# Two attention layers and two feed-forward layers on 8 cores: PV sums of two head groups in one bank, argmax by comparisons, expert results in two parts, and another order of the side pieces

### What does this kernel compute?

```python
x = x + attention0(layernorm(x))     # 16 heads of 8 features, softmax(q k^T / sqrt(8)) v, projection, bias
x = x + moe(layernorm(x))            # below
x = x + attention1(layernorm(x))
x = x + fp4_ffn(layernorm(x))        # silu(gate) * up, 352 hidden features

def moe(x):                          # N = 8 * 512 tokens of all sequences, E = 8 experts, C = N // E
    probs = softmax(x @ Wr + br)
    gate, idx = max(probs), argmax(probs)
    mask = one_hot(idx)
    pos = (cumsum(mask, axis=0) * mask)          # a token's place in its expert's queue
    mask = mask * (pos < C)                      # later tokens than C get nothing
    expert_in = einsum('nd,nec->ecd', x, dispatch)   # dispatch = gate * one_hot(idx) * one_hot(pos)
    h = relu(expert_in @ W1 + b1)
    eo = h @ W2 + b2
    return einsum('ecd,nec->nd', eo, gate * one_hot(idx) * one_hot(pos))
```

### What was edited?

- The PV sums of two groups of four heads (8 features each and the sum of probabilities) accumulate in one bank, by a window of 32 columns into a wider array of v; VectorE transposes, inverts and scales once for two groups. The pieces "o", "osum" and "oscale" stand twice in a unit where they stood four times.
- The argmax is made of a maximum, a comparison, a product with 8 - e and another maximum, over all four token blocks at once, in place of four MAX8 and four FIND_INDEX8.
- An expert result of 128 tokens ("y", "gated") is made in two parts of four experts each; the second is added to the first.
- The negated maxima go into `qkx` by two DMAs a group where four did it; a fourth part of zeros is carried along.
- The pieces that prepare and route a unit have other steps (PREPARE_BESIDE, ROUTE_BESIDE), as have the experts' pieces. The row loads of groups 2 and 3 stand inside the unit that uses them. The routed xT has a tile of its own. VectorE reads the projection and the logits two steps after TensorE's piece.

Lines of context and a few small edits (names of semaphores, keys of tables) are left out.

```diff
--- before.py
+++ after.py
@@ -37,6 +38,11 @@
...
 SQUARE = 32
+WITH = 2
@@ -55,22 +61,35 @@
...
 START = [n * U for n in range(CORES)] + [(CORES + 3) * U]
-ATTENTION = [(at + 16 * g, (kind, g)) for g in range(G) for at, kind in (
-    (15, "negsplit"), (19, "neg"), (44, "o"), (46, "osum"), (48, "oscale"))] + [(98, ("oback",)), (100, ("proj",))]
+ATTENTION = [(at + 16 * g, (kind, g)) for g in range(G) for at, kind in ((15, "negsplit"), (19, "neg"))]
+ATTENTION += [(at + 16 * (WITH * f + WITH - 1), (kind, f)) for f in range(G // WITH) for at, kind in (
+    (44, "o"), (46, "osum"), (48, "oscale"))] + [(98, ("oback",)), (100, ("proj",))]
...
 ] + [(-33 + 7 * g, ("rows", g)) for g in range(G)]
+PREPARE_BESIDE = [
+    (-66, ("load",)), (-60, ("stats", 0)), (-58, ("ln", 0)), (-44, ("xT", 0)), (-36, ("q",)), (-32, ("qsplit",)),
+    (-32, ("k",)), (-27, ("ksplit",)), (-14, ("xb",)), (-4, ("v",)),
+    (-21, ("rows", 0)), (-9, ("rows", 1)), (7, ("rows", 2)), (21, ("rows", 3)),
+]
 ROUTE = [(102, ("stats", 2)), (104, ("ln", 2)), (113, ("xT", 2)), (117, ("logits",)), (119, ("top",)),
-         (121, ("argmax",)), (123, ("tally",))]
-EXPERTS = [(122, ("gate",)), (124, ("maskT",)), (124, ("xg",)), (128, ("xgT",))]
-EXPERTS += [(U * (2 + e // 4) + (6, 26, 43, 57)[e % 4], ("h", e)) for e in range(E)]
-YSTEP = (U * 4 + 6, U * 4 + 43, (LAST - 1) * U + 101, (LAST - 1) * U + 101)
-EXPERTS += [(YSTEP[t], ("y", t)) for t in range(NT)]
-EXPERTS += [(YSTEP[t] + (13 if t > 1 else 1), ("gated", t)) for t in range(NT)]
+         (121, ("equal",)), (123, ("rank",)), (125, ("argmax",)), (127, ("tally",))]
+ROUTE_BESIDE = [(102, ("stats", 2)), (112, ("ln", 2)), (120, ("xT", 2)), (132, ("logits",)), (135, ("top",)),
+                (138, ("equal",)), (140, ("rank",)), (142, ("argmax",)), (144, ("tally",))]
+EXPERTS = [(128, ("gate",)), (130, ("maskT",)), (130, ("xg",)), (134, ("xgT",))]
+EXPERTS += [(U * (2 + e // 4) + (12, 24, 44, 52)[e % 4], ("h", e)) for e in range(E)]
+YSTEP = {(t, a): U * 4 + (12, 24, 44, 52)[2 * t + a] if t < 2 else (LAST - 1) * U + 101
+         for t in range(NT) for a in range(2)}
+EXPERTS += [(at, ("y", *n)) for n, at in YSTEP.items()]
+EXPERTS += [(at + (13 if n[0] > 1 else 3), ("gated", *n)) for n, at in YSTEP.items()]
@@ -112,8 +131,10 @@
...
     if unit == OWN + 1:
-        return sorted([(-START[unit] - 32, ("load",))] + ATTENTION + PREPARE[1:] + ROUTE, key=lambda s: s[0])
-    return (ATTENTION + (PREPARE_LAST + GATED if unit == LAST else PREPARE + ROUTE)
+        return sorted([(-START[unit] - 32, ("load",))] + ATTENTION + PREPARE_BESIDE[1:] + ROUTE_BESIDE,
+                      key=lambda s: s[0])
+    return (ATTENTION + (PREPARE_LAST + GATED if unit == LAST else PREPARE if unit == OWN else PREPARE_BESIDE)
+            + ([] if unit == LAST else ROUTE if unit in (OWN, LAST - 1) else ROUTE_BESIDE)
@@ -197,6 +218,15 @@
...
     return (unit * U + u) // PAIR % S_RING
+def vector_reads_at(step):
+    def late(at, piece):
+        return piece[0] in ("proj", "logits") and tile_at(at, 0) is not None
+    return ([(step - 2, piece, unit) for piece, unit in AT_STEP.get(step - 2, []) if late(step - 2, piece)]
+            + [(step, piece, unit) for piece, unit in AT_STEP[step] if not late(step, piece)])
@@ -300,16 +330,17 @@
...
         qx, kx = ([rows[:, :, j, :] for rows in qkx] for j in range(2))
-        vx = [sb(f"vx{s}", [P, NT, H, 32]) for s in range(2)]
+        vx_wide = [sb(f"vx{s}", [P, DH * (WITH - 1) + NT * H * SQUARE]) for s in range(2)]
+        vx = [wide[:, DH * (WITH - 1):].rearrange("p (t h j) -> p t h j", t=NT, j=SQUARE) for wide in vx_wide]
...
         negparts = sb("negparts", [P, P], BF16)
-        negparts_by_part = negparts[:, 0:HG * 3 * NT].rearrange("p (a h n t) -> p n a h t", a=2, h=2, n=3)
-        negT = sb("negT", [HG * 3 * NT, P], BF16)
+        negparts_by_part = negparts[:, 0:HG * 4 * NT].rearrange("p (h a n t) -> p n a h t", a=2, h=2, n=4)
+        negT = sb("negT", [HG * 4 * NT, P], BF16)
         pv_turned = sb("pv_turned", [P, T // SQUARE, SQUARE])
-        rsum = sb("rsum", [P, T // SQUARE])
+        rsum = sb("rsum", [P, T // SQUARE, WITH])
@@ -331,11 +362,15 @@
...
         xT = sb("xT", [P, T])
+        xT_routed = sb("xT_routed", [P, T])
         logit = sb("logit", [P, NT, E])
-        top = sb("top", [P, NT, 8])
-        where = sb("where", [P, NT, 8], U32)
+        behind = sb("behind", [P, NT, E])
+        top = sb("top", [P, NT])
+        equal = sb("equal", [P, NT, E])
+        rank = sb("rank", [P, NT, E])
+        first = sb("first", [P, NT])
@@ -455,6 +492,15 @@
...
             return w.rearrange("k (d g b a) -> k g a d b", g=G, b=2, a=2)[:, g]
+        def window(slot, kt, h):
+            at = DH * (WITH - 1) + SQUARE * (H * kt + h) - DH * (h // HG % WITH)
+            return vx_wide[slot][:, at:at + SQUARE]
+        def ones_of(slot):
+            return [vx[slot][:, :, HG * g:HG * (g + 1), at:at + 1]
+                    for g in range(G) for at in [WITH * DH + g % WITH - DH * (g % WITH)]]
@@ -643,12 +689,9 @@
                         wait_copied(sp, piece, unit)
-                        for a in range(2):
-                            first = ROWS * a + NEG
-                            for h in range(2):
-                                at = 3 * NT * (2 * a + h)
-                                sp.dma_start(qx[slot][first:first + 8 * 3:8, 2 * g + h, :],
-                                             negT[at:at + 3 * NT, :]).then_inc(neg_rows[2 * a + h], 16)
+                        for h in range(2):
+                            of_heads = slice(32 * h, 32 * (h + 1))
+                            sp.dma_start(qx[slot][NEG::16, 2 * g + h, :], negT[of_heads, :]).then_inc(neg_rows[h], 16)
@@ -671,9 +714,11 @@
...
                 for n in range(2):
-                    gp.memset(vx[n][:], 0.0)
+                    gp.memset(vx_wide[n][:], 0.0)
                     pool.drain()
-                    gp.memset(vx[n][:, :, :, DH:DH + 1], 1.0).then_inc(rows_fixed, 1)
+                    for ones in ones_of(n):
+                        last = gp.memset(ones, 1.0)
+                    last.then_inc(rows_fixed, 1)
@@ -933,15 +977,16 @@
...
                             wait_copied(pe, ("v",), unit)
-                        if kt == 0 and upto("o", unit, g) > 1:
-                            pe.wait_ge(pv_read, upto("o", unit, g) - 1)
+                        if kt == 0 and g % WITH == 0 and upto("o", unit, g // WITH) > 1:
+                            pe.wait_ge(pv_read, upto("o", unit, g // WITH) - 1)
...
                     for hh in range(HG):
-                        last = te.matmul(ps_pv[32 * hh:32 * (hh + 1), cols], vx[unit % 2][:, kt, HG * g + hh, :],
-                                         prob[:, b % P_RING, hh, cols], start=(kt == cols.start == 0),
-                                         stop=(kt == NT - 1 and cols.stop == T))
+                        last = te.matmul(ps_pv[SQUARE * hh:SQUARE * (hh + 1), cols],
+                                         window(unit % 2, kt, HG * g + hh), prob[:, b % P_RING, hh, cols],
+                                         start=(g % WITH == kt == cols.start == 0),
+                                         stop=(g % WITH == WITH - 1 and kt == NT - 1 and cols.stop == T))
@@ -1026,12 +1071,14 @@
...
                     if kind == "y":
-                        t = piece[1]
-                        for e in range(E):
-                            te.matmul(ps[:, 0:D], hT[:, e, P * t:P * (t + 1)], w2_sb[:, e, :], start=(e == 0),
-                                      stop=False)
-                        te.matmul(ps[:, 0:D], chosenT[:, P * t:P * (t + 1)], b2_sb[:], start=False, stop=True)\
-                          .then_inc(ps_filled, 1)
+                        t, a = piece[1:]
+                        tokens = slice(P * t, P * (t + 1))
+                        if a == 0:
+                            te.matmul(ps[:, 0:D], chosenT[:, tokens], b2_sb[:], start=True, stop=False)
+                        for e in range(4 * a, 4 * a + 4):
+                            last = te.matmul(ps[:, 0:D], hT[:, e, tokens], w2_sb[:, e, :], start=(a == 1 and e == 4),
+                                             stop=(e == 4 * a + 3))
+                        last.then_inc(ps_filled, 1)
@@ -1113,7 +1160,7 @@
...
                                      ALU.max, negate=True).then_inc(max_done, 1)
-                for piece, unit in AT_STEP[step]:
+                for at, piece, unit in vector_reads_at(step):
@@ -1142,27 +1189,29 @@
...
                     if kind == "o":
-                        g = piece[1]
-                        dve.wait_ge(block_done, upto("block", unit, NT * g + NT - 1))
-                        if upto("o", unit, g) > 1:
-                            dve.wait_ge(o_scaled, upto("o", unit, g) - 1)
+                        f = piece[1]
+                        dve.wait_ge(block_done, upto("block", unit, NT * WITH * (f + 1) - 1))
```

(88 more changed lines are left out.)

### What does the profiler show before the change?

How to read it: one execution, slowest core, us unless ns; L and a number is a source line. 1 busy time by engine, 2 the same in 40 slices (tenths; PEclk the granted TensorE clock), 3 DMA queues, 4 the chain that set the end, 5 groups by cost and what they waited for, 6 DMA issues and landing times.

```text
span 586.0 us, 9941 instructions; the slowest of 8 cores (578.1 to 586.0 us)
## 1 busy us (share of the span) xinstructions
PE 477.9 (82%) x3133; PEld 149.9 (26%) x3133; DVE 462.2 (79%) x772; ACT 352.3 (60%) x690; POOL 180.8 (31%) x319
## 2 busy tenths in 40 slices
PE   5988689889898989997888789888889854788686
PEld 2322122222222222323212212221222620112233
DVE  6687598898889889895989898999992557892476
ACT  2126478678778868774777668677778120578111
POOL 7162036315332630443054226300215230000013
PEclk8999899899999999997999889999998995699998
DMA  1324300320121023011211310320000004000000
GB/s 36 86 48 130 76 24 14 69 58 3 30 65 45 3 65 74 2 31 44 65 40 34 67 40 2 73 47 4 1 3 3 1 13 92 13 3 2 1 1 18
DMA packets 24914, 20.85 MB, mean 36 GB/s; under 512 B 7512, under 2 KB 22432, under 8 KB 24864
## 3 DMA queue, kind: packets, MB, share of 16 engines
q1 hardware_dynamic: 24864, 20.23, 14.9%
HBM read 4.43 MB, written 0.26 MB: 8 GB/s over the span
## 4 chain that ended last, share of the span: by engine, by line
PE 41%; SPq 17%; DVE 15%; issue 11%; ACT 6%; DMA 6%; POOLq 3%; POOL 1%; DVEq 0%; ACTq 0%
PE ps_pv L942 15%; SPq L636 9%; PE ps_ring L922 9%; DVE negmax L1114 8%; SPq L650 5%; ACT prob L770 5%; DMA qkx<-negT 5%; PE ps_s L926 3%; PE ps_ring L983 3%; PE ps_pv L864 2%; PE ps_ring L858 2%; POOLq L506 1%; DVE pv_turned L1152 1%; PE ps_ring L1024 1%; SPq L639 1%
## 5 line engine op out<-in xcount | busy, mean ns | idle before, releaser
L1114 DVE TENSOR_REDUCE negmax<-ps_s 128x2 f32<-128x1024 f32 x288 | 343.2, 1208 | 50.2 <-PE ps_s L926 48.0
L770 ACT ACTIVATE prob<-ps_ring 128x512 f32<-128x512 f32 x576 | 304.9, 599 | 102.4 <-PE ps_ring L922 99.9
L922 PE MATMUL ps_ring<-qkx 64*128 64x512 bf16 x576 | 180.0, 393 | 52.4 <-DMA qkx<-negT 28.3
L926 PE MATMUL ps_s<-qkx 64*128 64x512 bf16 x576 | 179.1, 402 | 15.3 <-DMA qkx<-zeros 8.1
L942 PE MATMUL ps_pv<-prob,vx 128*32 128x512 f32 (+1 forms) x1264 | 162.3, 587 | 9.9 <-ACT prob L770 4.7
L922 PEld LDWEIGHTS ps_ring<-qkx 64*128 64x128 bf16 x576 | 39.7, 94 | 222.1 <-issue 99.1
L481 POOL TENSOR_TENSOR negparts<-negmax,one 128x16 bf16<-128x16 f32 x36 | 7.8, 216 | 201.6 <-DVE negmax L1114 201.6
L864 PE MATMUL ps_pv<-zeros,identb 128*128 128x512 bf16 x168 | 45.3, 404 | 12.3 <-POOL identb L668 2.6
L1152 DVE STREAM_TRANSPOSE pv_turned<-ps_pv 128x512 f32<-128x512 f32 x36 | 25.5, 709 | 28.7 <-PE ps_pv L942 28.7
L926 PEld LDWEIGHTS ps_s<-qkx 64*128 64x128 bf16 x576 | 36.8, 94 | 26.9 <-DVE negmax L1114 13.8
L942 PEld LDWEIGHTS ps_pv<-prob,vx 128*32 128x32 f32 x1264 | 26.2, 110 | 65.8 <-issue 36.9
(11 more groups left out here) (197 smaller groups left out, 396.2 us busy)
## 6 DMA issues: line engine op xcount, KB each, us to landing
qkx<-parts SPq DMA_DIRECT2D x216, 64.0 KB, 2.0
qkx<-negT SPq DMA_DIRECT2D x144, 3.0 KB
x_before<-in_x SPq DMA_DIRECT2D x8, 256.0 KB, 3.0
w_sb<-in_w SPq DMA_DIRECT2D x2, 512.0 KB
qkx<-zeros SPq DMA_DIRECT2D x28, 32.0 KB, 1.9
out<-prob SPq DMA_DIRECT2D x2, 128.0 KB, 1.7
raw<-in_wd SPq DMA_DIRECT2D x1, 176.0 KB, 2.4
wv<-in_wv SPq DMA_DIRECT2D x2, 64.0 KB, 3.1
```

The source lines that it names most:

```text
L770: sc.activation(prob[:, b % P_RING, hh, :], ps_side[bank], ACT.Exp).then_inc(copied[bank], 1)
L922: te.matmul(ps_side[bank], kx[slot][rows, h2, P * kt:P * (kt + 1)], qx[slot][rows, h2, :], start=True, stop=True).then_inc(filled[bank], 1)
L926: last = te.matmul(out, q, k, start=True, stop=True)
L1114: ve.tensor_reduce(negmax[:, unit % 2, u + 1 - PAIR:u + 1], ps_s[pair_place(unit, u)][:], X, ALU.max, negate=True).then_inc(max_done, 1)
```

### What were the times without the change?

| | us |
|---|---|
| median of 3 runs | 585.18 (584.16 to 585.58) |
| the profiled execution: its own time | 587.76 |
| its span, slowest core (all cores 578.1 to 586.0) | 586.0 |
| PE (TensorE) busy | 477.9 (82%) |
| DVE (VectorE) busy | 462.2 (79%) |
| ACT (ScalarE) busy | 352.3 (60%) |
| POOL (GpSimd) busy | 180.8 (31%) |

### What was predicted before the run?

The prediction took TensorE to set the pace, with only about 4.8 us idle a unit to win. About 1.9 us a unit over seven full units is 13 us; 585.2 less 13 gives 572 us, range 561 to 582.

### What happened to the run time?

The changed kernel takes 553.3 us, median of 4 runs (552.15 to 554.46); beside it the kernel before took 584.67 us (583.03 to 585.58).

What follows compares the result with a forecast made beforehand.

Steps and rivals of the forecast that it cites:

- 1 to 1.5 us a unit from the rows of maxima.: TensorE's waits ahead of the turned scores: two issues of negated-maxima rows instead of four, fewer row loads ahead; 1 to 1.5 us a unit.
- The direction: Whole kernel: faster by over 0.3% at 0.84, within 0.3% at 0.07, slower by over 0.3% at 0.09.
- about 1 us a unit and not 3: VectorE's work: fewer transposes and reciprocals, shorter index search, estimated 3 us a unit less, most of it not on the path.
- TensorE sets the pace, so only its idle time of about 4.8 us a unit is to be had.: TensorE, the fuller engine in two 55 us stretches: its matmuls stay, so only about 4.8 us idle a unit can be won.
- said to keep nearly all its time: First unit, like the last one and the serial ending: keeps nearly all of its time.
- 0.5 to 0.8 us a unit where long pieces fall beside VectorE's extra work.: Score pairs: VectorE is earlier as long TensorE pieces fall beside its extra work, not on other pairs; 0.5 to 0.8 us a unit.
- The feared stall: Two row loads inside their unit, products read two steps later from three banks: 1 us a unit each, giving about 590 us.

### Why was the prediction wrong in size?

The main cause of the measured outcome: before, TensorE waited for the rows of negated maxima, and now it does not. The waits on the slowest core of before, as the profile names them (us in all, times, longest):

```profile
PE ps_ring L922 <- DMA qkx<-negT: 28.3, 24, 5.2
```

The profile does not name all of them. Counted by the landing of the rows in the trace (TensorE idle until at most 0.25 us after the rows that a group's first turned scores need), it is 32.1 us in 28 waits, and 25.2 to 32.1 us over the eight cores. Sending the rows by two DMAs in place of four, with their layout and nothing else changed, left 3.9 us of that (put down to "issue" or to VectorE by the profile) and took the kernel from 584.75 to 564.37 us: 20.4 of the 31 us. The rest is taken apart only in part. The new steps of the other pieces shorten units 2 and 3 by 2.5 to 2.9 us each at full clock, and moving four of TensorE's long pieces by one pair of score tiles in the changed kernel cost 14.0 us. The bank shared by two groups is worth 4 to 5 us on cores whose clock does not fall. What each gives by itself does not add up to the whole, since they overlap: all new steps alone gave 24 us (561.88), because they also clear the queue ahead of the maxima. They do not make the two DMAs needless: with the old four left in, 13.3 us of waits for the rows remained.

Point by point:

- **"1 to 1.5 us a unit from the rows of maxima."** This is the step that failed. The prediction's own rows had 5.0 us of this wait in 110 us, about 2.5 us a unit, and the whole span has hardly more (28.3 us over nine units, 3.1 a unit). So the wait was seen, and only half of it was credited, for seven of nine units. Two DMAs were said to save the issue time of two, 1.5 us, and that was counted about once a unit; but a unit sends four groups of rows, and each can gain it. The rows that the first heads need landed 3.3 us after the first issue with four DMAs, as these heads wait for the third of them, and 1.7 us with two, as they wait for the first. An estimate from the 28 waits of before: 1.6 us off each, or the whole of a shorter one, is 25.7 us. Measured by the landing they fell by 28.2 us, with the row loads still ahead of them, and the time by 20.4.
- **The direction** (faster, by TensorE's waits and not by VectorE's lighter work) was right in the main. Undoing the shared bank alone left 554.41 us, not to be told from 553.3, though VectorE then does 36 transposes again. But a fall of the clock in the changed kernel hides a part: cores with a mean clock of 0.975 took 543.5 to 545.2 us with the shared bank and 547.9 to 549.6 us without. VectorE's busy time fell by 9.0 us, about 1 us a unit and not 3.
- **"TensorE sets the pace, so only its idle time of about 4.8 us a unit is to be had."** This rested on two stretches of 55 us with expert work in them. In unit 6, without any, TensorE was busy 42.70 of 50 us, idle 7.3. It now is idle 3.4 of 45 us. And the first unit, which was said to keep nearly all its time, went from 51.4 to 42.0 us, the largest gain of all; by the profile 7.5 us of the waits for the rows stood in it.
- **What a wait costs beside itself was left out.** Behind some of the long ones the granted clock falls to half. On the kernel before, around such a wait of 2.8 us (stretch, its length, busy time of TensorE, its weight loads, VectorE, ScalarE and GpSimd, then granted clock, DMA share and GB/s):

```profile
260.00:264.00 4.00, 3.35 (x26) 1.35 (x24) 3.84 (x10) 2.40 (x5) 0.00 (x0) 1.00 0.26 55
264.00:268.00 4.00, 1.45 (x8) 0.36 (x12) 1.63 (x5) 1.20 (x3) 3.15 (x4) 0.71 0.15 32
268.00:272.00 4.00, 4.00 (x20) 2.63 (x13) 0.88 (x1) 0.25 (x1) 1.46 (x2) 0.50 0.35 79
```

  TensorE is busy 1.45 of 4 us, and then all of the next 4 us at 0.50 of full speed, which is the 1.2 GHz level, with VectorE starved. The slowest core of before had five stretches of lowered clock between 60 and 445 us, four of them at such waits, of 1.8 to 5.2 us; the other cores had one to three. With two DMAs in the same kernel the eight cores had none to two. Two cores of one execution of before show the price: both waited about as long for the rows (32.1 and 30.2 us), one had 27 us of lowered clock and a span of 586.0 us, the other 3.4 us and 578.1. It is not the main part of the gain, since the fastest cores differ as much: 578.1 us before, 557.9 with two DMAs. The Trainium skill, "TensorE: Matmul & The Clock Gate", section "HAM oscillation — how this bites in real kernels", describes a kernel whose DMA waits make the clock fall again and again, so that each wait costs more than its length. The trace agrees for four of the 28 waits of the slowest core; behind the others no fall began.
- **"0.5 to 0.8 us a unit where long pieces fall beside VectorE's extra work."** The size was too small. With all new steps against the kernel that has only its row loads moved and two DMAs, units 2 and 3 are 2.5 to 2.9 us shorter, units 5 and 6 1.3 to 1.5. With four long pieces one pair off in the changed kernel a unit is 2.2 to 2.7 us longer: VectorE's transposes of PV wait for TensorE in 15 waits where they had two (14.2 us more), and the reductions behind them start later. That the long piece ahead of the last PV matmuls is what holds them is read from the order of the pieces; it was not measured piece by piece.
- **The feared stall** (row loads inside the unit that uses them, and products read two steps later) did not show: among TensorE's larger waits the only one for row loads is that at the start (7.3 us, 8.1 us before). But the row loads' place was indeed touchy: with three of four one step ahead of the rows of maxima the kernel took 630.78 us.
- **A loss that nobody named** is in unit 1. TensorE waits 3.03 to 3.06 us on every core for the normed input of the router, which GpSimd has not finished. Where the clock then stayed up the unit took 50.7 us, as long as before (50.4 to 52.1) but 2.2 us longer than with two DMAs alone (48.5); where it fell for long, 55.2 to 55.4.

### What carries over to other kernels?

A small DMA on the path of a pipeline is to be measured from the moment its source is ready to the moment its first reader starts, with everything ahead of it in its queue and with the number of issues before the part that is read first; two DMAs in place of four were worth 20 us here. A saving is to be multiplied by how often it applies, here four times a unit, and held against the whole wait. What the clock loses behind a long wait comes on top, on some cores. Where two engines alternate in pairs, try long pieces of one beside long pieces of the other; four pieces one pair off cost 14 us here. And a wait that the profile does not name is not shown to be gone: compare the landing of the data with the start of its reader.

### What did the runs show that was not expected?

- **The same wait may or may not drop the clock.** In one execution of the changed kernel all eight cores waited 3.03 to 3.06 us for the router's normed input near 102 us; on core 2:

```profile
102.37 1.09 PE L903 MATMUL ps_ring<-ident,xn 128*128 128x128 f32 x4 [3.06 <-POOL xn L565]
```

  Cores 1 and 2 then ran at half clock for 13.7 us, cores 0 and 6 for 3.4 us, and the other four not at all; the spans are 550.3 and 550.4, 547.1 and 548.3, and 543.6 to 545.2 us. First core 2, then core 5:

```profile
103.00:107.00 4.00, 4.00 (x20) 0.63 (x18) 1.23 (x1) 1.89 (x4) 1.64 (x3) 0.50 0.00 0
107.00:111.00 4.00, 4.00 (x20) 2.11 (x20) 1.90 (x2) 2.17 (x4) 0.00 (x0) 0.50 0.02 4
111.00:115.00 4.00, 4.00 (x24) 0.59 (x16) 2.96 (x8) 2.06 (x4) 0.00 (x0) 0.50 0.24 56
```

```profile
103.00:107.00 4.00, 4.00 (x37) 1.65 (x33) 2.91 (x3) 3.39 (x8) 1.50 (x2) 1.00 0.02 4
107.00:111.00 4.00, 3.12 (x28) 0.62 (x20) 3.64 (x8) 2.46 (x6) 0.00 (x0) 1.00 0.20 49
111.00:115.00 4.00, 3.85 (x30) 1.55 (x28) 3.60 (x9) 3.50 (x7) 0.35 (x2) 1.00 0.48 127
```

- **A small VectorE operation took 0.62 us in place of 0.18 us beside GpSimd.** The comparison `equal` came 8 times on core 2. In four of them a GpSimd operation of 1.04 us was under way and it took 0.61 to 0.62 us, in a fifth one of 2.15 us and it took 1.41 us; in the other three it took 0.18 to 0.19 us. An example, GpSimd's row first:

```profile
224.26 1.04 POOL L563 TENSOR_TENSOR xc<-x_before,moments 128x512 f32<-128x512 f32 x1 [0.23 <-issue]
```

```profile
224.74 0.61 DVE L1250 TENSOR_TENSOR equal<-logit,top 128x32 f32<-128x32 f32 x1
```

  VectorE's ends 0.05 us after GpSimd's, at 225.35. The Trainium skill, "SBUF — State Buffer", section "SBUF: two separate sides", says that a VectorE operation with two inputs in SBUF and a GpSimd operation that reads SBUF exclude each other for the whole instruction; the eight cases agree. No run here moved one of the two away, so it is read from the trace and not tested. It cut the argmax's gain: 0.18 + 0.62 + 0.18 + 0.17 us against 4 x (0.15 + 0.16 + 0.07) us before.
